# Fewer, wider weight transfers for a mixture-of-experts layer with overflow blocks, and the next layer's weights on another queue

### What is the reference?

```python
def _L0_ffn_ref(x, router_w, gate_w, up_w, down_w):
    B, T, D, F, E, K = (2, 256, 512, 192, 16, 2)
    scores = jnp.einsum('btd,de->bte', x, router_w).astype(jnp.float32)
    probs = jax.nn.softmax(scores, axis=-1)
    routing_weights, routing_idx = jax.lax.top_k(probs, K)
    routing_weights = routing_weights / jnp.sum(routing_weights, axis=-1, keepdims=True)
    one_hot = jax.nn.one_hot(routing_idx, E, dtype=x.dtype)
    combine = jnp.einsum('btk,btke->bte', routing_weights, one_hot)
    g = jnp.einsum('btd,edf->ebtf', x, gate_w)
    u = jnp.einsum('btd,edf->ebtf', x, up_w)
    h = jax.nn.silu(g) * u
    expert_out = jnp.einsum('ebtf,efd->ebtd', h, down_w)
    return jnp.einsum('ebtd,bte->btd', expert_out, combine)

h = _L0_tok_ref(x, L0_tok_W, L0_tok_b)
h = h + _L0_attn_ref(_layernorm(h), ...)
h = h + _L0_ffn_ref(_layernorm(h), ...)      # the change is here
h = h + _L1_attn_ref(_layernorm(h), ...)
h = h + _L1_ffn_ref(_layernorm(h), ...)      # 512 -> 2048 -> 512 with Hadamard rotations
```

### What was edited?

- A gate and up block of an overflow expert comes in one transfer (all 384 columns in the order in which they are stored) in place of three. The down weights still come in two, but the second now brings the whole plane of rests, 128 rows in place of 64. For static experts the pair's plane is brought once, with the even expert.
- TensorE multiplies by all 384 columns at once, in place of 256 and 128. Which half of the last 128 columns is gate and which is up depends on the expert; ScalarE takes Silu of both halves, and VectorE forms both possible products, each with a factor per row that is the row's share or zero (`evod`, from `row_kinds()` for overflow blocks). The hidden row is therefore 256 wide, and the second down product runs over 128 rows in place of 64.
- GpSimd fills tables for this and clears the rest planes of the odd slots.
- The next layer's weights (`l1_w`, `ffn_w`, `ws_dp`) are issued by ScalarE in place of SyncE; `l1_w` and `ffn_w[0]` stand in its order at unit 6.

```diff
@@ -117,6 +117,8 @@
         row_at = sb("row_at", [P, CAP])
         steps32 = sb("steps32", [P, 7])
         upto = sb("upto", [P, E, E])
+        block_of_row = sb("block_of_row", [P, UNITS - STATIC])
+        evod = sb("evod", [P, UNITS, 2])
         ones_b = sb("ones_b", [P, P], BF16)
         before_b = sb("before_b", [P, P], BF16)
 
...
@@ -180,8 +183,8 @@
             ring = sb("ring", [P, SLOTS * SLOT], F32, s)
             B["y_hi"] = sb("y_hi", [P, C], F32R, s)
             B["y_lo"] = sb("y_lo", [P, C], F32R, s)
-            B["hm"] = [sb(f"hm{j}", [P, F], F32, s) for j in range(2)]
-            B["silu"] = sb("silu", [P, F], F32, s)
+            B["hm"] = [sb(f"hm{j}", [P, 2 * P], F32, s) for j in range(2)]
+            B["silu"] = sb("silu", [P, 2, P], F32, s)
             B["ht"] = sb("ht", [P, 2, P], F32, s)
             B["back"] = [sb(f"back{j}", [P, TILES, P], F32R, s) for j in range(3)]
             B["xg"] = [sb(f"xg{j}", [P, KC, 2 * P], F32, s) for j in range(2)]
...
@@ -281,16 +284,20 @@
         def dn_raw(g):
             return slot(g)[:, KC * GU:].rearrange("p (c n) -> p c n", c=2)
 
+        def rest_raw(g):
+
+            return dn_raw(g - g % 2 if g < E else g)[:, 1, :]
+
         def blocks(u):
             return range(4 * u, min(4 * u + 4, BLOCKS))
 
         def gu_loads(u):
 
-            return 16 * sum(len(blocks(n)) * (1 if n < STATIC else 3) for n in range(u % 3, u + 1, 3))
+            return 16 * sum(len(blocks(n)) for n in range(u % 3, u + 1, 3))
 
         def dn_loads(u):
 
-            return 32 * sum(len(blocks(n)) for n in range(u % 3, u + 1, 3))
+            return 16 * sum(len(blocks(n)) * (1 if n < STATIC else 2) for n in range(u % 3, u + 1, 3))
 
         def gu_bank(u):
             return bank[2 + u % 2]
@@ -393,9 +400,10 @@
 
             def down_of_expert(e):
 
-                own = slice(e % 2 * HALF, (e % 2 + 1) * HALF)
-                sp.dma_start(dn_raw(e)[:, 0, :], moe_dn[e // 2][:, e % 2, :]).then_inc(ld_dn[e // 4 % 3], 16)
-                sp.dma_start(dn_raw(e)[HALF:P, 1, :], moe_dn[e // 2][own, 2, :]).then_inc(ld_dn[e // 4 % 3], 16)
+                if e % 2:
+                    sp.dma_start(dn_raw(e)[:, 0, :], moe_dn[e // 2][:, 1, :]).then_inc(ld_dn[e // 4 % 3], 16)
+                else:
+                    sp.dma_start(dn_raw(e), moe_dn[e // 2][:, 0:3:2, :]).then_inc(ld_dn[e // 4 % 3], 16)
 
             for e in range(5):
                 gate_up_part(e)
@@ -434,13 +442,8 @@
                     else:
                         at = g - E
                         held[g] = sp.value_load(B["xi"][0:1, at:at + 1], min_val=0, max_val=E - 1)
-                        used, rows, odd = held["count"] > at, bass.ds(held[g] * P, P), held[g] % 2
-                        to = gu_raw(g)
-                        sp.dma_start(to[:, :, 0:2 * P], any_gu[rows, :, 0:2 * P], cond=used).then_inc(ld_gu[u % 3], 16)
-                        sp.dma_start(to[:, :, 2 * P:2 * P + HALF], any_gu[rows, :, bass.ds(odd * -HALF + (GU - HALF), HALF)],
-                                     cond=used).then_inc(ld_gu[u % 3], 16)
-                        sp.dma_start(to[:, :, 2 * P + HALF:GU], any_gu[rows, :, bass.ds(odd * HALF + 2 * P, HALF)],
-                                     cond=used).then_inc(ld_gu[u % 3], 16)
+                        sp.dma_start(gu_raw(g), any_gu[bass.ds(held[g] * P, P)], cond=held["count"] > at
+                                     ).then_inc(ld_gu[u % 3], 16)
 
             def downs_of_unit(u):
 
@@ -449,27 +452,19 @@
                     if g < E:
                         down_of_expert(g)
                     else:
-                        used, odd, pair = held["count"] > g - E, held[g] % 2, held[g] // 2 * P
-                        sp.dma_start(dn_raw(g)[:, 0:1, :], any_dn[bass.ds(pair, P), bass.ds(odd, 1), :], cond=used
+                        used, rows = held["count"] > g - E, bass.ds(held[g] // 2 * P, P)
+                        sp.dma_start(dn_raw(g)[:, 0:1, :], any_dn[rows, bass.ds(held[g] % 2, 1), :], cond=used
                                      ).then_inc(ld_dn[u % 3], 16)
-                        sp.dma_start(dn_raw(g)[HALF:P, 1:2, :], any_dn[bass.ds(pair + odd * HALF, HALF), 2:3, :], cond=used
-                                     ).then_inc(ld_dn[u % 3], 16)
+                        sp.dma_start(dn_raw(g)[:, 1:2, :], any_dn[rows, 2:3, :], cond=used).then_inc(ld_dn[u % 3], 16)
 
             gates_of_unit(3)
+            sp.wait_ge(rest_cleared, SLOTS // 2)
             sp.wait_ge(index_ready, 2)
             held["count"] = sp.value_load(B["xi"][0:1, E - 1:E], min_val=0, max_val=E - 1)
             for u in range(STATIC, UNITS):
                 gates_of_unit(u)
                 downs_of_unit(u - 1)
             downs_of_unit(UNITS - 1)
-            sp.wait_ge(gu_done, 6)
-            sp.wait_ge(dn_done, 6)
-            sp.dma_start(l1_raw[:], l1_w).then_inc(ld_l1, 16)
-            sp.dma_start(ffn_first[:], ffn_w[0]).then_inc(ld_ffn[0], 16)
-            sp.wait_ge(moe_done, 1)
-            sp.dma_start(wsdp[:], ws_dp.to_broadcast([P, C])).then_inc(ld_wsdp, 16)
-            for g in range(1, 4):
-                sp.dma_start(ffn_late[:, 4 * (g - 1) * FCH:4 * g * FCH], ffn_w[g]).then_inc(ld_ffn[g], 16)
             for t in range(TILES):
                 sp.wait_ge(out_ready, t + 1)
                 sp.dma_start(by_pos[2 * t], h[0:HALF, t, :]).then_inc(stored, 16)
@@ -507,7 +502,22 @@
                 pool.affine_select(upto[:, 8 * j:8 * j + 8, :], onesf[:].rearrange("p (a b) -> p a b", a=8),
                                    [[1, 8], [-1, E]], ALU.is_ge, 0.0, base=8 * j, channel_multiplier=0
                                    ).then_inc(tables_made, 1)
-            pool.wait_ge(tables_made, 7)
+            for j in range(4):
+                rows = slice(CAP * j, CAP * (j + 1))
+                pool.wait_ge(tables_made, 7 + 3 * j)
+                pool.iota(block_of_row[rows, :], [[4, UNITS - STATIC]], base=j, channel_multiplier=0,
+                          allow_small_or_imprecise_dtypes=True).then_inc(tables_made, 1)
+                for n in range(2):
+                    pool.memset(evod[rows, 0:STATIC, n], float(j % 2 == n)).then_inc(tables_made, 1)
+            pool.wait_ge(tables_made, 19)
+            for n in range(1, 8, 2):
+                pool.memset(slot(n)[:, KC * GU + C:], 0.0).then_inc(rest_cleared, 1)
+            pool.wait_ge(qkv0_done, 3 * TILES)
+            pool.wait_ge(tern_done, KC)
+            pool.wait_ge(sum0_done, TILES)
+            for n in range(9, SLOTS, 2):
+                pool.memset(slot(n)[:, KC * GU + C:], 0.0).then_inc(rest_cleared, 1)
+            pool.wait_ge(rest_cleared, SLOTS // 2)
             rsqrt(1, rstd_moe)
             rsqrt(2)
 
@@ -611,7 +621,7 @@
                                ).then_inc(back_ready, 1)
                 if u:
                     act.wait_ge(share_ready, u)
-                act.activation(B["spare"][:], share_bank(u), ACT.Copy, accum_out=B["share"][:, u:u + 1]).then_inc(share_ready, 1)
+                act.activation(B["spare"][:], share_bank(u), ACT.Copy, accum_out=B["share"][:, u, 0:1]).then_inc(share_ready, 1)
 
             def turned_hidden(u):
 
@@ -624,7 +634,8 @@
                 act.wait_ge(gu_done, u + 1)
                 if u:
                     act.wait_ge(hm_ready, u)
-                act.activation(B["silu"][:], gu_bank(u)[:, 0:F], ACT.Silu).then_inc(silu_done, 1)
+                act.activation(B["silu"][:], gu_bank(u)[:].rearrange("p (a n) -> p a n", a=4)[:, 0:3:2, :], ACT.Silu
+                               ).then_inc(silu_done, 1)
 
             def rows_out_high(u):
 
@@ -661,6 +672,10 @@
                 rows_out_high(u - 1)
                 if u + 1 < UNITS:
                     way_back(u + 1)
+                if u == 6:
+                    act.wait_ge(dn_done, 6)
+                    act.dma_start(l1_raw[:], l1_w).then_inc(ld_l1, 16)
+                    act.dma_start(ffn_first[:], ffn_w[0]).then_inc(ld_ffn[0], 16)
                 if u in (1, 3):
                     selected_later(2 + u // 2)
                 if u in (2, 4):
@@ -685,6 +700,9 @@
             turned_back(9)
             act.wait_ge(moe_done, 1)
             sum_kept(1)
+            act.dma_start(wsdp[:], ws_dp.to_broadcast([P, C])).then_inc(ld_wsdp, 16)
+            for g in range(1, 4):
+                act.dma_start(ffn_late[:, 4 * (g - 1) * FCH:4 * g * FCH], ffn_w[g]).then_inc(ld_ffn[g], 16)
             turned_back(10)
             xt_whole(4)
 
...
@@ -989,18 +1007,6 @@
                                                  start=(k % 2 + t == 0 and x is x_hi), stop=(k % 2 + t == 2 and x is x_lo))
                     last.then_inc(gathered, 1)
 
-            def hidden_columns(ap, main):
-
-                both = ap[:, 0:GU].rearrange("p (a n) -> p a n", a=2)
-                return both[:, :, 0:P] if main else both[:, :, P:F]
-
-            def weight_columns(g, k, main):
-
```

(62 more changed lines are left out.)

### Where does the old version spend its time?

The page is one execution under the profiler, slowest core; times in us unless marked ns, Lnnn a source line. Parts: engine busy times, 40 slices in busy tenths (PEclk is TensorE's granted clock), DMA queues, the critical chain, the costliest instruction groups (busy, mean ns, idle before and its releaser), DMA issues.

```text
span 267.4 us, 4565 instructions
## 1 busy us (share of the span) xinstructions
PE 233.3 (87%) x1665; PEld 158.3 (59%) x1665; DVE 182.0 (68%) x365; ACT 111.1 (42%) x187; POOL 7.6 (3%) x25
## 2 busy tenths in 40 slices
PE   8699988969899978665876989979999999999994
PEld 3455544537774535341434235726599989999982
DVE  0969999786886645504346653978767896788893
ACT  2799373126333331200112254251467563653550
POOL 0410000000000000000000010000000000000000
PEclk9979999999999997977599999999999999999999
DMA  6996699999829979964230498970000000000002
GB/s 220 429 405 253 221 383 384 278 348 410 216 100 398 272 226 239 263 170 110 71 108 4 172 431 353 429 304 1 0 2 1 2 0 2 0 0 2 0 0 78
DMA packets 22087, 48.72 MB, mean 182 GB/s; under 512 B 9329, under 2 KB 13169, under 8 KB 20402
## 3 DMA queue, kind: packets, MB, share of 16 engines
q1 hardware_dynamic: 21906, 48.18, 52.1%
q10 hardware_dynamic: 160, 0.26, 0.3%
HBM read 56.82 MB, written 0.52 MB: 214 GB/s over the span
## 4 chain that ended last, share of the span: by engine, by line
PE 45%; SPq 26%; DMA 13%; issue 6%; DVE 5%; ACT 3%; ACTq 0%
PE bank L1217 11%; PE bank L1234 5%; DMA s_big_raw<-down_w 5%; DMA s_ffn_first<-ffn_w 5%; PE bank L1118 5%; PE bank L868 4%; SPq L440 4%; SPq L439 4%; SPq L442 3%; DMA s_big_raw<-att_w 3%; SPq L455 3%; PE bank L801 3%; SPq L453 3%; SPq L397 3%; PE bank L802 3%
## 5 line engine op out<-in xcount | busy, mean ns | idle before, releaser
L1018 PE MATMUL bank<-s_ring,s_xg 128*32 128x256 f32 (+1 forms) x496 | 27.2, 376 | 8.5 <-DMA s_ring<-moe_gu 8.5
L1217 PE MATMUL bank<-s_xf_hi,s_f_hi 128*128 128x256 f32 x128 | 31.5, 284 | 0.0
L1217 PE MATMUL bank<-s_xf_hi,s_f_lo 128*128 128x256 f32 x128 | 31.4, 283 | 0.0
L1018 PEld LDWEIGHTS bank<-s_ring,s_xg 128*32 128x32 f32 x496 | 18.2, 125 | 16.9 <-issue 12.7
L1217 PEld LDWEIGHTS bank<-s_xf_hi,s_f_hi 128*128 128x128 f32 x128 | 24.5, 191 | 0.8 <-issue 0.5
L1041 PE MATMUL bank<-s_ring,s_ht 128*32 128x512 f32 (+1 forms) x124 | 18.2, 661 | 7.4 <-issue 6.9
L1217 PEld LDWEIGHTS bank<-s_xf_hi,s_f_lo 128*128 128x128 f32 x128 | 24.5, 191 | 0.3
L845 PE MATMUL bank<-s_big_raw,s_con 128*128 128x512 f32 x32 | 16.0, 606 | 3.9 <-DMA s_big_raw<-down_w 3.9
L1795 DVE TENSOR_TENSOR s_f_lo<-s_ffn_late,s_f_hi 128x1024 fp32r<-128x1024 f32 x12 | 14.7, 1225 | 5.1 <-ACT s_f_hi L696 5.0
L1118 PE MATMUL bank<-s_l_raw,s_xt 128*128 128x512 f32 (+1 forms) x48 | 18.2, 528 | 0.0
L1654 DVE TENSOR_TENSOR s_y_lo<-bank,s_y_hi 128x512 fp32r<-128x512 f32 x8 | 5.5, 690 | 18.5 <-ACT s_y_hi L634 18.5
(11 more groups left out here) (268 smaller groups left out, 476.0 us busy)
## 6 DMA issues: line engine op xcount, KB each, us to landing
s_ring<-moe_gu SPq DMA_DIRECT2D x16, 768.0 KB
s_ring<-moe_dn SPq DMA_DIRECT2D x31, 256.0 KB
s_ring<-moe_gu SPq DMA_DIRECT2D x15, 512.0 KB
s_ffn_late<-ffn_w SPq DMA_DIRECT2D x3, 2048.0 KB, 18.0
s_big_raw<-att_w SPq DMA_DIRECT2D x4, 1024.0 KB, 8.8
s_big_raw<-down_w SPq DMA_DIRECT2D x4, 1024.0 KB, 8.0
s_ring<-moe_dn SPq DMA_DIRECT2D x31, 128.0 KB
s_ring<-moe_gu SPq DMA_DIRECT2D x30, 128.0 KB
```

The source lines that it names most:

```text
L1018: last = pe.matmul(hidden_columns(gu_bank(u)[rows], main), B["xg"][u // 2 % 2][:, k, at:at + CAP], weight_columns(g, k, main), start=(k == ...
L1217: pe.matmul(tb(j, n)[:, 0:TOK], M[w][j][:, k, n * P:(n + 1) * P], M["xf_hi"][:, k, :], start=(w == "w_hi" and k == 0), stop=False)
```

### What were the times without the change?

| | |
|---|---|
| time before, median of 3 (lowest to highest) | 268.95 us (267.7 to 271.05) |
| time of the profiled execution | 269.29 us |
| its span | 267.4 us |
| TensorE busy | 233.3 us (87%) |
| VectorE busy | 182.0 us (68%) |
| ScalarE busy | 111.1 us (42%) |
| SyncE's part of the chain that ended last ("SPq") | 26% |
| gate and up products (L1018), x496 | 27.2 us busy; 8.5 us idle before, behind the transfer of the gate weights |
| down products (L1041), x124 | 18.2 us busy; 7.4 us idle before |
| masked product of gate and up (L1646) on VectorE, x8 | 414 ns each |
| packets of all queues | 22087, of which 9329 under 512 B |
| moved | 48.72 MB, mean 182 GB/s |

### Faster or slower?

New time over old: 0.923, so faster.

The change makes the kernel faster: 248.88 us (median of 4, 247.51 to 250.28) against 269.69 us beside it, a ratio of 0.923 (95% interval 0.915 to 0.932). In a later session, with six runs, it was 247.21 us against 269.73 us, a ratio of 0.918 (0.912 to 0.923). Medians are of all runs of a kernel, ratios only of those within 1.5% of its fastest, so the two can differ a little.

A forecast was written before the change was run, and what follows sets the result against it. The prediction took SyncE's serial issue of overflow weights to bound the kernel from 80 to 150 us, then TensorE's pace: 268.95 - 22.7 + 0.6 - 0.8 + 2.5 = 248.5 us, stated as 248, 80% range 242 to 255.

The forecast's parts named there:

- The largest term: Unit 7 of the overflow blocks starts at 119.8 us against 142.53 once TensorE's pace rules: 22.7 us earlier.
- SyncE's issues bound the stretch: From 80 to 150 us SyncE's serial issues of overflow weights bind; its work on 15 overflow blocks falls by roughly half.
- larger packets as a help: For the overflow weights, larger packets should lift the DMA above 251 GB/s; no separate time given.
- TensorE's own pace sets this part afterwards: In overflow units 4 to 7, TensorE without waits takes 6.5 us a unit, 8.3 us with a gather.
- the tail grows by 0.6 us, by extra VectorE work: From unit 7 to the sum's statistics, 12.3 us stays and the masked product adds about 0.6 us.
- the earlier weights of the next layer save 0.8 us: Next layer's weights no longer stand behind SyncE's list; their 3.91 us wait goes, counted as 0.8 us.
- The 2.5 us for late weights and for VectorE's folding of other weights: Allowance of 2.5 us: 128 KB more per used block, VectorE folding no longer hidden, late weights in units 4 to 6.
- The way to the other side: Bytes bind 80 to 150 us: 3.7 us more transfer, 1 to 2 us VectorE, 274 us; slower by over 2%: 0.02.

### Why the forecast of 248 us came out, and where its steps were off

The forecast was 248 us (242 to 255), against 248.88 us measured. The largest term had the right size. The smaller ones did not, and that their errors cancelled to within 1 us of the median was luck.

**The main cause.** Before the change the weights of the overflow blocks came too late for TensorE, because one serial list on SyncE carried both many issues and slow transfers. The change shortened the expert part, from the first gate and up product to the first statistics of the sum, from 80.3 to 56.9 us. Of these 23.4 us, 14.7 us are waiting that TensorE no longer does (16.4 us idle before, 1.65 us after). Putting three transfers per block back with large packets lengthened it to 67.0 us (+10.1, and by the fastest runs at most about +8.4), putting small packets back in one transfer to 64.2 us (+7.2), and both together, cut by columns as in the kernel before, to 74.8 us (+17.8). Those two causes thus hold 17.8 of 23.4 us, and they add to within a few us. The other 5.6 us lie in the static down weights (eight issues for a unit in place of four), the arithmetic on whether an expert's number is even or odd, and TensorE's shorter down products, as far as the traces tell; that was not run by itself.

**That SyncE's issues bound the stretch: half right.** The forecast took this from the chain of waits before, where SyncE's lines led. The chain shows which engine was busy last, not whether it was held up by its own work or by a full queue. In the kernel before, the DMA share from 84 to 112 us was 0.95 at 262 GB/s, so the queue was full of small packets at the same time; behind 112 us it was not (0.74, then 0.17), and SyncE's own work was the limit. The forecast named larger packets as a help but gave them no price; they were worth 7.2 us, measured by one transfer of small packets for each block.

**That TensorE's own pace sets this part afterwards: right, and this carried the forecast.** It took 6.5 us for a unit and 8.3 us with a gather of token rows from units that did not wait, and set the last of the eight units, unit 7, 22.7 us earlier. After the change the steps between units 2, 3 and 4 were 8.39 us, with the gather, and 6.24 us. From the first gate and up product to that of unit 7 the kernel took 142.53 - 74.46 = 68.1 us before and 122.94 - 77.91 = 45.0 us after, 23.0 us less. It did not need to know which of the two supply limits was the real one: once neither held TensorE up, the pace decided. One part of the gain it took along without naming it: the units that did not wait ran at a granted clock of 1.00, while in the kernel before the mean of the expert part was 0.89 and products of 2.8 us took 4.2 to 4.7 us between the waits. Of the 23.4 us, 8.7 us are such shorter busy time (63.94 us against 55.28); some 1.3 us of them are products that are shorter at full clock too, so an estimate for the clock is about 7 us. Every profile with waits of over 1 us in this part had a mean clock of 0.89 to 0.95 there, and all four without had 1.00.

**That the tail grows by 0.6 us, by extra VectorE work: wrong in sign.** From unit 7's gate product to the statistics it fell from 12.27 to 11.90 us; two down products there took 1.92 us each in place of 2.06 and 2.04. VectorE's masked product became longer but was not on the path: for unit 7 it ended at 127.2 us, and TensorE came to use it only at 128.8 us.

**That the earlier weights of the next layer save 0.8 us: not found.** The wait of 3.91 us before ScalarE's first cast of them is gone, yet the part from the statistics to the end became 0.46 us longer. ScalarE now spends 1.43 us on three issues just where its copy is on the path, and with these transfers on SyncE again this part took 112.2 us in place of 113.1. The 3.91 us wait was absent there too, and the part was 0.4 us shorter than the 112.6 us before the change. Once SyncE's list was short, the move to another queue cost 0.9 us and had nothing left to give.

**The 2.5 us for late weights and for VectorE's folding of other weights: mis-sized.** TensorE waited 0.57 us for weights in all, at the down products of unit 4, and no wait of TensorE ends at VectorE's folding. What used up the room instead was not in the sum: in the profiled run TensorE's granted clock was at the lower of its two levels, 1.2 GHz, for nearly all of the time from 66 to 72 us (0.50 to 0.59 of 2.4 GHz in windows of 2 us) and for part of the time from 18 to 24 us (0.72), and the expert part began 3.45 us later than before the change. A second profile of the same kernel had neither drop, began it at 73.99 us and took 245.64 us. That run, without the drops, is 2.4 us under the forecast, still in its range.

**The way to the other side, 274 us if the stretch is bound by bytes: refuted.** The kernel after moves 0.9 MB more, and moved 406 GB/s in place of 262 from 84 to 112 us. The stretch was bound by SyncE's issues and by the size of the packets, not by bytes.

### What carries over to other kernels?

When a serial issuing engine leads the chain of waits, look at the DMA share and the GB/s of the same stretch before calling it issue-bound: here both limits were there, and on one serial list they added (10.1 and 7.2 us singly, 17.8 us together). Count, too, what the waits did to the clock: here an estimated 7 of 23.4 us. For the forecast of a change that speeds up a supply, take the consumer's pace from those of its units that did not wait; it bounds the gain whatever the supply's limit was. Do not move issues to an engine that is on the path behind them once the queue they left is short enough; here that cost 0.9 us.

### What did the runs show of the hardware?

- **GpSimd's writes blocked a VectorE instruction completely.** The product of 128x512 fp32 from SBUF to SBUF took 2.29 us in place of 0.49 us while GpSimd cleared four planes one after the other from 15.37 us on, 1.92 us in all, and 0.49 us with those clears elsewhere. The Trainium skill, "SBUF — State Buffer", section "Who interferes with whom", says that VectorE in a 2-port mode and GpSimd contend for a shared pair of ports and that the loser "**fully blocks**"; the trace agrees with the block, and here it lasted over four clears in a row; in which mode the product ran, the trace does not show. TensorE stood idle for 2.16 us behind it, yet ScalarE was busy throughout (1.90 to 2.00 us of the 2 from 16 to 18 us), and without the clears the expert part began only 0.2 us earlier (73.78 against 73.99 us, both without a drop of the clock).
- **TensorE's clock drops come and go in the same code.** The kernel after, with 2.2 us of idle TensorE at 15.9 to 18.1 us, had a granted clock of 0.65 from 18 to 20 us in one profile and 1.00 in another. The drop at 66 to 72 us came in one of the two, though TensorE had done the same products with the same gaps (0.15, 0.59 and 0.49 us) in the 5 us before it; of six profiles with this early part three had it. Five of the six later runs of that kernel spread over 3.1 us (245.6 to 248.8; the sixth took 250.5), the six with the clears moved, where TensorE was busy for 1.71 of the 2 us from 16 to 18 us, over 0.9 us (245.5 to 246.5). Whether the idle stretch makes the later drops more likely was not settled.
- **A stretch of mostly 512 B packets ran at 317 GB/s, one of mostly 2 to 6 KB packets at 405 GB/s,** both with full DMA engines. The Trainium skill, "DMA: Bandwidth & Descriptors", section "Specifications", gives 512 B as the smallest size for line rate. The stretch did not reach the 405 GB/s of the larger packets, but every second of these 512 B packets did not start on a multiple of 256 B, and no run here has them all aligned, so the figure is neither borne out nor refuted.
